# Matmuls of zeros in the TensorE gaps of an audio tower's first two stages

**Trace summary.** One profiled execution on the slowest core, in us unless ns is written; L12 is line 12 of the kernel. 1 busy time (PEld: TensorE's weight loads), 2 busy tenths in 40 slices (PEclk: granted clock), 3 DMA queues, 4 the chain that ended last, 5 costly groups with the idle time before them and its releaser, 6 DMA issues.

```text
span 210.0 us, 3091 instructions; the slowest of 8 cores (200.9 to 210.0 us)
## 1 busy us (share of the span) xinstructions
PE 175.2 (83%) x1057; PEld 113.7 (54%) x1057; DVE 117.3 (56%) x249; ACT 97.1 (46%) x172; POOL 58.3 (28%) x92
## 2 busy tenths in 40 slices
PE   7696996998943977467885999999998999899981
PEld 2352993996831445343442548433435758557981
DVE  4259666395495128840698688685001536788711
ACT  2276933423522120042343453748883399774430
POOL 4023867424115030032315140121620100609000
PEclk9889699799995558995899799999999999999999
DMA  4895100000393948539062000000000000000001
GB/s 105 203 274 167 51 3 0 0 3 0 57 113 66 156 95 182 84 93 132 4 135 61 2 0 3 2 0 5 0 0 3 2 2 3 0 0 0 3 0 55
DMA packets 12196, 10.84 MB, mean 52 GB/s; under 512 B 1050, under 2 KB 11673, under 8 KB 12182
## 3 DMA queue, kind: packets, MB, share of 16 engines
q1 hardware_dynamic: 11700, 10.25, 25.3%
q10 hardware_dynamic: 482, 0.41, 0.9%
HBM read 7.70 MB, written 2.92 MB: 51 GB/s over the span
## 4 chain that ended last, share of the span: by engine, by line
PE 52%; ACT 14%; DVE 12%; DMA 11%; issue 5%; POOL 3%; SPq 2%; ACTq 0%; POOLq 0%; DVEq 0%
PE ps L589 8%; PE ps L663 7%; PE ps L644 6%; PE ps L538 5%; PE ps L624 5%; DVE m L1065 5%; PE ps L529 4%; ACT pt L850 4%; DMA stack11d<-parts 4%; PE ps L726 4%; DMA ks<-stack11d 4%; DMA xT<-xt_dram 3%; DVE m L1063 2%; PE ps L705 2%; PE ps L715 2%
## 5 line engine op out<-in xcount | busy, mean ns | idle before, releaser
L850 ACT ACTIVATE pt<-ps 125x750 f32<-125x750 f32 (+2 forms) x42 | 31.7, 797 | 19.1 <-PE ps L644 18.9
L624 PE MATMUL ps<-ks,qs 96*128 96x375 bf16 (+2 forms) x108 | 23.6, 312 | 4.5 <-DMA ks<-stack11d 1.5
L1063 DVE TENSOR_REDUCE m<-ps 125x1 f32<-125x625 f32 (+1 forms) x24 | 20.3, 870 | 5.2 <-PE ps L626 5.1
L1300 POOL TENSOR_SCALAR_AFFINE_SELECT pt<-pt 125x500 f32<-125x500 f32 x18 | 11.3, 636 | 40.2 <-ACT pt L850 40.2
L529 PE MATMUL ps<-nT,W 96*128 96x375 f32 x48 | 20.4, 572 | 2.4 <-ACT nT L820 2.4
L589 PE MATMUL ps<-hs,ws 128*128 128x376 f32 x108 | 20.6, 354 | 1.9 <-ACT hs L804 1.9
L663 PE MATMUL ps<-pt,vaug 125*32 125x375 f32 (+2 forms) x216 | 19.6, 447 | 2.4 <-POOL pt L1300 2.3
L589 PEld LDWEIGHTS ps<-hs,ws 128*128 128x128 f32 x108 | 20.0, 202 | 2.4 <-issue 2.4
L644 PE MATMUL ps<-qs,ks 98*128 98x375 bf16 (+2 forms) x108 | 20.0, 298 | 1.5 <-issue 0.8
L1065 DVE TENSOR_REDUCE m<-ps 125x2 f32<-125x750 f32 (+3 forms) x18 | 17.6, 1021 | 6.2 <-PE ps L626 6.2
L624 PEld LDWEIGHTS ps<-ks,qs 96*128 96x128 bf16 x108 | 9.7, 106 | 13.2 <-issue 4.6
(11 more groups left out here) (162 smaller groups left out, 300.3 us busy)
## 6 DMA issues: line engine op xcount, KB each, us to landing
W<-w_dram SPq DMA_DIRECT2D x3, 384.0 KB, 8.8
qs<-stack00d SPq DMA_DIRECT2D x2, 562.5 KB, 6.4
W<-w_dram SPq DMA_DIRECT2D x1, 744.0 KB, 15.9
R<-rows_dram SPq DMA_DIRECT2D x1, 626.5 KB
stack00d<-parts SPq DMA_DIRECT2D x2, 281.2 KB, 6.4
stack11d<-parts SPq DMA_DIRECT2D x2, 281.2 KB, 9.0
ks<-stack11d SPq DMA_DIRECT2D x2, 281.2 KB, 7.4
qs<-stack20d SPq DMA_DIRECT2D x2, 281.2 KB, 4.7
```

What stands on the lines that cost most here:

```text
L624: nc.tensor.matmul(d[0:WL, c + HALF * v:c + HALF * v + n], q, ks[0:STACK, HG * g + h + k, HTP * v:HTP * v + n], start=True, stop=(v < u))
L850: ins = nc.scalar.activation(heads_pt[:, n % PSLOTS, h:h + heads, a:HALF], ring(key)[0:P, :].rearrange("p (h c) -> p h c", h=heads)[:, :, ...
L1063: ins = nc.vector.tensor_reduce(dst, ring(key)[0:P, C1:C1 + z0], AX.X, ALU.max)
L1300: ins = nc.gpsimd.affine_select(out=diag, in_=diag, compare_op=ALU.is_ge, fill=0.0, base=0, pattern=[[0, HG], [1, P]], channel_multiplier=-1)
```

**Timings so far.**

- time, median of 3 (lowest to highest): 211.28 us (210.36 to 211.64)
- the profiled execution's own time: 211.72 us
- its span, slowest core: 210.0 us
- spans of the eight cores: 200.9 to 210.0 us
- TensorE busy, weight loads: 83%, 54%
- VectorE, ScalarE, GpSimd busy: 56%, 46%, 28%
- chain that ended last: PE, ACT, DVE, DMA, issue: 52%, 14%, 12%, 11%, 5%

**Reference program.**

```python
def _L0_tok_ref(x, W_in, conv_w, conv_b, W_x, W_z, W_out, gamma, beta):
    xe = jnp.einsum('bld,ed->ble', x, W_in)
    xc = conv(xe.transpose(0, 2, 1), conv_w) + conv_b      # depthwise, 4 taps
    h = silu(xc.transpose(0, 2, 1))
    xg = silu(jnp.einsum('ble,fe->blf', h, W_x))
    zg = silu(jnp.einsum('ble,fe->blf', h, W_z))
    y = jnp.einsum('blf,df->bld', xg * zg, W_out)
    return gamma * (y - mean) / (std + EPS) + beta

h = _L0_tok_ref(x, ...)
h = h + _L0_attn_ref(_layernorm(h, axis=-1), ...)
h = h + _L0_ffn_ref(_layernorm(h, axis=-1), ...)
```

**Patch.** The table of zero matmuls has more entries and larger numbers, and the entry ahead of the scores of group 0 is gone. Until the first `pv`, a step's zero matmuls go to `acc` and run before the step waits for its ring banks; from there on they go to the ring banks after that wait, as before.

```diff
-WARM = 10
+WARM = 13
...
-WARMERS = {('xz', 0, 0): 10, ('y', 0): 6, ('s1', 0, 0, 0, 0): 5, ('yt', 2, 1): 2, ('ot', 1): 3, ('p', 1): 2, ('n2', 1): 3, ('sf', 2, 0): 5}
+WARMERS = {('xz', 0, 0): 18, ('y', 0): 15, ('qk', 0, 0): 4, ('nt', 1): 24, ('qk', 0, 1): 4,
+           ('s1', 2, 0, 0, 0): 2, ('mt', 1, 0): 7, ('pv', 0, 0, 0): 9, ('mt', 0, 1): 8,
+           ('yt', 2, 1): 2, ('ot', 1): 3, ('p', 1): 2, ('n2', 1): 3, ('sf', 1, 0): 3,
+           ('sf', 2, 0): 5}
...
+            accumulating = False
             for key in ORDER:
                 what = key[0]
+                if at(key) == 1 and what == "pv":
+                    accumulating = True
+                for n in range(0 if accumulating and in_ring(key) else WARMERS.get(key, 0)):
+                    nc.tensor.matmul(acc[:, 0:BANK], warm[:, 0:128], warm[:, :], start=True, stop=True)
                 if in_ring(key):
                     d = ring(key)
                     for old in OLD[key]:
                         pe.wait_ge(*done(*last_step(old)))
-
-                    for n in range(WARMERS.get(key, 0)):
+                    for n in range(WARMERS.get(key, 0) if accumulating else 0):
                         nc.tensor.matmul(d[:, 0:BANK], warm[:, 0:128], warm[:, :], start=True, stop=True)
```

**Estimate beforehand.** TensorE was taken to bound the first two stages only in part, with waits and a lower clock. Core 3's span: 210.0 less 5.3 (3.2 and 2.1), then 2 less 0.7, near 203.4; time 204.0 us, range 199.0 to 208.5.

**Effect.** The kernel now needs 3.2% less time.

The changed kernel takes 206.79 us (median of 4, 203.59 to 209.53; a fifth execution took 205.11) against 211.36 us before (median of 4), with a ratio of 0.968 and a 95% interval of 0.960 to 0.976. So by the medians the time fell by 4.6 us, and by the ratio by 3.2%, or 6.8 us. The profiled execution took 206.64 us, with a span of 204.8 us on core 3, again the slowest.

What follows compares the result with a forecast made beforehand.

Steps and rivals of the forecast that it cites:

- Step 1: Gate stage on core 3: filling gaps ahead of the gate matmuls (1.4 us) and output projection (1.75 us) takes back 3.2 us.
- Step 2: Ahead of the scores of group 0: dropping five zero matmuls, 2.13 us on the chain of waits, saves 2.1 us.
- Step 3: Scores, second-half key projections and first products, at half clock between 60 and 102 us: 2 us more, less 0.7.
- overruns: Added zero matmuls that outlast the gap they fill: a loss of 0.7 us.
- The strongest way to be slower: Ahead of the second transposes: 24 half-clock zero matmuls take 10.2 us in a 5.41 us gap, about 216 us; slower 0.08.

**Why the prediction was right in direction and size, and wrong in its terms.**

The prediction was 204.0 us, within 199.0 to 208.5, against 211.3 before; measured were 206.8 us. The time lies in the range. The fall is 4.6 us by the medians and 6.8 us by the ratio of 0.968, where 7.3 were forecast. The terms behind that number did less well, and with the 1.7 us by which the one execution known then exceeded its span, their sum was 205.1 and not 204.0 us.

**Main cause.** The change is faster because zero matmuls fill gaps behind which TensorE's clock was at half, so that the matmuls there run at full clock. The largest share that the runs tell apart is in the first attention steps. The 26 zero matmuls there (2, 7, 9 and 8) bring the ratio from 0.985 (0.980 to 0.991), which the change reaches without them, to 0.968 (0.960 to 0.976) with them: 208.7 us against 206.8. By the mean span of the eight cores over all executions that is 3.0 us (202.8 against 199.7) of the 5.8 us between the kernel before (205.5) and the change. Before the change TensorE waited there, on core 0, 1.6 us for the maxima and 2.2 us for GpSimd's mask, the granted clock was 0.50 to 0.51 around and behind these waits, the 1.2 GHz level, and the values' projection took 4.15 us instead of 2.17. From the second transpose of maxima to the third the cores took 14.2 us in the mean, with the change 11.2. The 9 ahead of the products alone gave 12.7 us there, the 7 ahead of the transpose alone 12.3, and neither of the two 14.2: each gap's matmuls pay in the stretch behind that gap, and the two add up (1.5 and 1.9 us alone, 3.0 together). The 8 ahead of the fourth transpose go with another 1 us: from there to the end it took 89.5 to 89.6 us in each of the three kernels that have them, 90.4 to 91.0 in the five that don't. TensorE waits there for the maxima, on core 0 before the change and, with the zero matmuls in the gap, after it:

```profile
113.54 0.37 PE L631 MATMUL ps<-idf,m 125*24 125x125 f32 x1 [1.94 <-DVE m L1075]
```

```profile
104.20 1.67 PE L576 MATMUL ps<-warm 128*128 128x512 bf16 x7
106.00 0.28 PE L638 MATMUL ps<-idf,m 125*24 125x125 f32 x1
```

In the five kernels without the 8 the wait is 1.94 us on every core, and on 31 of their 40 cores the clock falls within some 2 us of that transpose; in the three that have them it falls there on none. These 8 were not tried alone.

The Trainium skill, "TensorE: Matmul & The Clock Gate", section "Part 1: The HAM clock gate", says that "the default state is throttled, and activity releases the throttle." The rows agree as far as the filled gaps go: zero matmuls, too, are activity that keeps 1.00.

**Step 1, the gate stage (forecast 3.2 us on the slowest core).** The size of the stage was read rightly: the first gate matmuls fell from 11.02 to 9.47 us and the first output projection from 4.84 to 3.16 us, 3.2 us on core 3. But not every core was slow there (core 4 ran it at full clock before), so the mean over the cores is 2.2 us, 56.1 to 53.9. With 10, 10 and 6 zero matmuls again in this stage it took 56.1 us, while the kernel took 207.09 us, 0.3 more than the full change; the intervals of the two ratios (0.960 to 0.981 and 0.960 to 0.976) cannot tell 2 us from nothing. How much of the 2.2 us reaches the end is not settled, but two numbers speak for most of it: the mean span of the cores over all executions was 201.5 us with the old numbers and 199.7 with the change, and the change without its attention group was still 1.5% faster than before (ratio 0.985), while of what it had left, the five and the matmuls around the norm gave nothing that shows when they were tried.

**Step 2, the five zero matmuls (forecast 2.1 us).** This step failed. The five, ahead of the first scores, stood on the chain of waits for 2.13 us, but dropped alone from the kernel before they gave nothing: 211.32 us, ratio 1.000 (0.995 to 1.005). TensorE on core 3 then waited 2.6 instead of 1.1 us for the transfer of the third group's queries. The error was to read a piece of the chain as a saving, without asking which wait ends next. The chain of the changed kernel on core 3 is made of these transfers (start us, us, what):

```profile
51.79 8.88 DMA stack11d<-parts
...
62.56 8.57 DMA stack21d<-parts
...
73.06 5.49 DMA qs<-stack20d
...
80.85 3.65 DMA rowsd<-mrow
...
87.20 7.52 DMA ks<-stack11d
```

From 52 to 95 us, 34.1 of the 43 us on this chain (8.88 + 8.57 + 5.49 + 3.65 + 7.52) are transfers and not TensorE's work.

**Step 3, the rest of the second stage (forecast 2 us, less 0.7 for overruns).** Too small in its gross: 3.0 us between the second and third transpose of maxima and 0.9 us behind the fourth, in the mean of the cores. Core 3, which the prediction took its numbers from, had less to gain behind the second transpose than the others: it ran at full clock from 80.7 to 94.3 us before the change, and its values' projection took 2.17 us already. And the step lacked a loss: from the third to the fourth transpose the cores took 16.0 us in the mean instead of 13.6. There the clock fell on some cores and stayed low for 10 to 14 us of nearly unbroken work. The windows view of core 3 with the change, and of core 6 in the kernel with the gate stage's old numbers (the third number from the end is the granted clock, the number behind the stretch's length is TensorE's busy time):

```profile
97.00:108.00 11.00, 10.74 (x56) 5.10 (x55) 7.16 (x10) 3.54 (x5) 1.27 (x2) 0.53 0.43 94
```

```profile
93.00:105.00 12.00, 11.49 (x56) 5.43 (x54) 7.75 (x11) 3.90 (x5) 3.27 (x4) 0.64 0.33 76
```

The loss shows in the three kernels that have all the attention's zero matmuls (16.0, 14.9 and 15.1 us) and not in the five others (13.6 to 13.9). The traces show what comes before it. The first scores behind the third transpose need keys by a transfer; with the change core 1 (19.3 us for this stretch) waits for it, and core 5 (13.4 us) does not:

```profile
90.75 0.58 PE L631 MATMUL ps<-ks,qs 96*128 96x375 bf16 x2 [1.75 <-DMA ks<-stack11d]
```

```profile
92.86 0.37 PE L631 MATMUL ps<-ks,qs 96*128 96x375 bf16 x2
```

In these three kernels eight cores took 17.5 to 19.3 us, and TensorE waited 0.85 to 1.75 us for this transfer on every one of them. The other 16 cores took 13.4 to 14.4 us and waited for it 0.88 us at most, about half of them not at all. The clock fell within 0.7 us of the end of that wait or of the next one, for VectorE's maxima. In the five other kernels TensorE waited there for this transfer on one core only, for 0.57 us. So the loss goes with arriving ahead of the keys: TensorE, faster through the steps before, opens a gap that was not there before. That is read from the traces; which of the zero matmuls bring it was not tried, and why the clock then stays low for so long stays open. The overruns did not show: 24 zero matmuls took 5.34 us in a gap of 5.41.

**The 32 around the second norm** were counted as a help. Without them the kernel took 204.99 us, ratio 0.964, no slower than with them, within an interval of 0.8% to either side: the projections went back to 5.34 us at half clock, and TensorE waited for the transfers all the same (2.5 and 1.1 us on core 0).

**The strongest way to be slower** (zero matmuls at half clock that outlast their gap, 216 us) did not come, since the zero matmuls of the long gap took 0.22 us each, 5.34 to 5.35 us for all 24 on each of the eight cores: begun right behind real work, they ran at full clock.

In sum 6.6 us of span were forecast, and 4.5 us came in the mean over the cores: the 2.1 us of the five were not there, the way to the fourth transpose took 2.4 back, the gate stage gave 2.2 instead of 3.2, and the attention steps gave 3.9 and the way to the first scores 0.8, where 2 less 0.7 had been put down. That the range held although a step of 2.1 us gave nothing is in part luck: the errors have different signs.

**What to carry to other kernels.**

Fill the gap right ahead of the stretch whose matmuls stand on the path, one gap at a time, and time each group alone: here 26 zero matmuls carried most of what could be told apart, and 32 others nothing that shows. Where a stretch ends in a wait for a transfer, faster matmuls ahead of it only lengthen the wait, and the longer wait can cost the clock behind it, as on eight cores here. A piece on the chain of waits is worth its length only up to the next wait that ends close behind it.

**What the runs showed of the hardware that was not expected.**

The granted clock can stay near half while TensorE is almost always busy: 10.74 us of 11.00 at a mean of 0.53 (core 3 of the changed kernel, 97 to 108 us), 11.49 us of 12.00 at 0.64 (core 6 with the old numbers of zero matmuls in the gate stage). The Trainium skill, "TensorE: Matmul & The Clock Gate", section "Part 1: The HAM clock gate", has activity release the throttle; here work did not for some 10 us, and the measurement decides.
